# Causal mask of the diagonal score blocks in an attention kernel: a TensorE product replaced by a GpSimd select on the probabilities

## The diff under test

The fifth product on diagonal units, its two constant tiles, their load and their conversion are taken out. GpSimd instead sets the future keys of a diagonal unit to zero in `probs`, in place, behind the exponential (`drop_future`), and the value product of that unit waits for GpSimd (`mask_done`) instead of for the exponential. GpSimd issues it in its program order, two steps ahead of the diagonal unit's own step, between its other work.

```diff
-        mask_kq = sb("mask_kq", [P, P], BF16)
-        ident_bf = sb("ident_bf", [P, P], BF16)
...
+            def drop_future(g, qt):
+
+                u = LAST[qt]
+                pool.wait_ge(*front[0])
+                pool.wait_ge(exp_done, NS + g * NU + u + 1)
+                four = probs[:, u % NP_, :].rearrange("p (j n) -> p j n", j=HG)
+                nc.gpsimd.affine_select(four, four, [[0, HG], [1, P]], ALU.is_ge, 0.0, base=0,
+                                        channel_multiplier=-1).then_inc(mask_done, 1)
+                front[0] = (mask_done, g * NT + qt + 1)
+
+            drop_future(0, 0)
+
             def body(g, par, more):
-                front[0] = (q_lo_done, NTR + (g + 1) * NPJ)
                 for u, pieces in enumerate(SIDE if more else LAST_SIDE):
+                    if u + LAG in LAST:
+                        drop_future(g, LAST.index(u + LAG))
+                    elif more and u + LAG == NU:
+                        drop_future(g + 1, 0)
                     for kind, i in pieces:
                         if kind == "q":
                             add(g + 1, i)
                         elif kind == "y":
+                            pool.wait_ge(*front[0])
                             pool.wait_ge(var2, i + 1)
                             nc.gpsimd.tensor_tensor(stat2[:, i, 9:10], stat2[:, i, 8:9], mhalf[:, 0:1],
                                                     ALU.pow).then_inc(rstd2, 1)
+                            front[0] = (rstd2, i + 1)
                         elif kind == "t":
+                            pool.wait_ge(*front[0])
                             pool.wait_ge(xn2_done, i + 1)
                             nc.gpsimd.tensor_tensor(x1[:, i, :], x1[:, i, :], gbias[:, :], ALU.add).then_inc(x1_bias, 1)
+                            front[0] = (x1_bias, i + 1)
                     if more and u - HI_DELAY - 1 in PROJ_STEP:
                         remainder(g + 1, 1 - par, PROJ_STEP.index(u - HI_DELAY - 1))
...
-            act.dma_start(gtmp[:, 0, 0:P], mask_kq_d).then_inc(in_mask_kq, 16)
...
-            act.wait_ge(in_mask_kq, 16)
-            act.wait_ge(in_ident, 16)
-            nc.scalar.activation(mask_kq[:, :], gtmp[:, 0, 0:P], ACT.Copy).then_inc(masks, 1)
-            nc.scalar.activation(ident_bf[:, :], ident[:, :], ACT.Copy).then_inc(masks, 1)
...
-            act.wait_ge(masks, 1)
...
-            pe.wait_ge(masks, 2)
...
-                last = nc.tensor.matmul(b, ones_r[:, :], shift[:, qt, :, :], start=False, stop=(kt < qt))
-                if kt == qt:
-                    last = nc.tensor.matmul(b, ident_bf[:, :], mask_kq[:, :].unsqueeze(1).broadcast_to([P, HG, P]),
-                                            start=False, stop=True)
-                last.then_inc(score_ready, 1)
+                nc.tensor.matmul(b, ones_r[:, :], shift[:, qt, :, :], start=False, stop=True).then_inc(score_ready, 1)
 
             def value_product(g, par, u):
 
                 qt, kt = UNITS[u]
                 n = g * NU + u
                 ob = out_bank(qt)
-                pe.wait_ge(exp_done, NS + n + 1)
+                if kt == qt:
+                    pe.wait_ge(mask_done, g * NT + qt + 1)
+                else:
+                    pe.wait_ge(exp_done, NS + n + 1)
                 if kt == 0:
```

More of the change, by code:

```diff
@@ L169, in build @@
 def build(nc, x_d, wqa_d, wqb_d, wkva_d, wkvb_d, wo_d, gq_d, gkv_d, fw_d, fb_d, c_d, wmod_d,
-          ident_d, trig_d, tabc_d, tabs_d, mask_d, mask_kq_d, out_d):
+          ident_d, trig_d, tabc_d, tabs_d, mask_d, out_d):
     ctx = ExitStack()
@@ L286, in build @@
             sem("in_" + n) for n in ("ident", "g", "trig", "tab", "mask", "wo", "fw"))
-        in_mask_kq = sem("in_mask_kq")
-        masks = sem("masks")
+        mask_done = sem("mask_done")
         consts = sem("consts")
@@ L1245, in tables @@
     return {"ident": np.eye(P, dtype=f), "trig": np.concatenate([cos, sin], 1), "tab_cos": tab_cos, "tab_sin": tab_sin,
-            "mask": mask, "mask_kq": np.ascontiguousarray(mask[:, CH - P:].T)}
+            "mask": mask}
 _INS = ["L0_attn_hidden_states", "L0_attn_w_q_a", "L0_attn_w_q_b", "L0_attn_w_kv_a", "L0_attn_w_kv_b", "L0_attn_w_o",
```

## The computation

```python
...
    scores = jnp.einsum('bhqd,bhkd->bhqk', q, k) * scale
    causal = jnp.tril(jnp.ones((S, S), dtype=bool))
    scores = jnp.where(causal, scores, jnp.finfo(scores.dtype).min)
    attn = jax.nn.softmax(scores, axis=-1)
    out = jnp.einsum('bhqk,bhkd->bhqd', attn, v)
    out = out.transpose(0, 2, 1, 3).reshape(B, S, N_HEADS * V_DIM)
    return out @ w_o
...
    h = _layernorm(x, axis=-1) * (1 + ca) + sa
    x = x + ga * _L0_attn_ref(h, ...)
    h = _layernorm(x, axis=-1) * (1 + cb) + sb
    x = x + gb * _L0_ffn_ref(h, ...)
```

## Where the time went without the edit

| | before |
|---|---|
| time, median of 3 runs | 457.25 us (456.9 to 459.9) |
| the profiled execution: time, span | 457.34 us, 455.4 us |
| PE busy | 405.5 us (89%) |
| DVE busy | 351.2 us (77%) |
| ACT busy | 251.0 us (55%) |
| POOL busy | 190.6 us (42%) |
| chain that ended last, share of PE | 78% |
| the mask product, L886 | 40 times, first at 83.5 us, last at 425.7 us |
| its moving tile, its weights | 128x512 from `mask_kq` (bf16), `ident_bf` |

### Profiler output for the unedited kernel

One profiled execution on the slowest core, in us unless ns is written; L12 is line 12 of the kernel. 1 busy time (PEld: TensorE's weight loads), 2 busy tenths in 40 slices (PEclk: granted clock), 3 DMA queues, 4 the chain that ended last, 5 costly groups with the idle time before them and its releaser, 6 DMA issues.

```text
span 455.4 us, 9562 instructions
## 1 busy us (share of the span) xinstructions
PE 405.5 (89%) x3618; PEld 306.0 (67%) x3618; DVE 351.2 (77%) x803; ACT 251.0 (55%) x520; POOL 190.6 (42%) x151
## 2 busy tenths in 40 slices
PE   0694898999999999999999999999999999999813
PEld 0694567677777777777776777777777777777501
DVE  3517745688998688998688997788998678986667
ACT  0163466757677666676567586567587333343150
POOL 0202255968562537553447454348354211111202
PEclk9997979899999999999999999999999999999955
DMA  8990000000000000000000000000000200000002
GB/s 234 213 307 2 1 2 0 1 2 2 0 2 2 1 1 1 2 1 1 1 1 2 2 1 1 3 0 3 2 1 1 94 0 2 2 1 1 1 0 92
DMA packets 7663, 11.28 MB, mean 25 GB/s; under 512 B 2081, under 2 KB 6562, under 8 KB 7458
## 3 DMA queue, kind: packets, MB, share of 16 engines
q1 hardware_dynamic: 5282, 8.72, 6.9%
q10 hardware_dynamic: 2336, 1.97, 1.4%
HBM read 9.64 MB, written 1.05 MB: 23 GB/s over the span
## 4 chain that ended last, share of the span: by engine, by line
PE 78%; DVE 9%; issue 4%; ACT 4%; ACTq 3%; POOL 1%; DVEq 0%
PE ps L814 11%; PE ps L901 10%; PE ps L881 9%; PE ps L884 8%; PE ps L882 8%; PE ps L883 8%; PE ps L825 4%; PE ps L911 4%; PE ps L804 2%; PE ps L886 2%; PE ps L806 2%; PE ps L805 2%; ACTq L504 2%; ACT swapped L557 2%; PE ps L723 1%
## 5 line engine op out<-in xcount | busy, mean ns | idle before, releaser
L636 ACT ACTIVATE probs<-ps 128x512 f32<-128x512 f32 x180 | 106.3, 595 | 130.8 <-PE ps L884 99.0
L414 POOL TENSOR_TENSOR swapped<-swapped,tab_sin 64x512 f32<-64x512 f32 x36 | 48.2, 1339 | 127.6 <-ACT swapped L557 127.6
L1082 DVE CUSTOM_DVE_ANT_0 ps<-ps,mask 128x512 f32<-128x512 f32 (+3 forms) x160 | 77.8, 494 | 20.5 <-PE ps L814 20.2
L814 PE MATMUL ps<-k_hi,q_hi 128*128 128x512 f32 (+2 forms) x240 | 84.2, 394 | 4.2 <-ACT swapped L557 3.7
L881 PE MATMUL ps<-q_hi,k_hi 128*128 128x512 f32 x180 | 76.5, 425 | 0.5 <-ACT probs L636 0.5
L882 PE MATMUL ps<-q_lo,k_hi 128*128 128x512 f32 x180 | 71.2, 396 | 0.0
L884 PE MATMUL ps<-shift,ones_r 128*128 128x512 f32 x180 | 71.2, 396 | 0.0
L883 PE MATMUL ps<-q_hi,k_lo 128*128 128x512 f32 x180 | 71.0, 394 | 0.0
L1154 DVE TENSOR_TENSOR added<-added,probs 128x512 f32<-128x512 f32 x70 | 70.2, 1003 | 0.8
L424 POOL TENSOR_TENSOR q_lo<-q_full,q_hi 128x512 fp32r<-128x512 f32 x40 | 55.8, 1396 | 19.0 <-ACT q_hi L562 16.1
L1162 DVE RECIPROCAL rec<-ps 128x128 f32<-128x128 f32 x40 | 38.3, 956 | 29.1 <-PE ps L911 28.6
(11 more groups left out here) (157 smaller groups left out, 554.2 us busy)
## 6 DMA issues: line engine op xcount, KB each, us to landing
wqb<-in_L_attn_w_q_b_dram SPq DMA_DIRECT2D x1, 1920.0 KB, 16.9
wkvb<-in_L_attn_w_kv_b_dram SPq DMA_DIRECT2D x1, 1120.0 KB, 22.4
x<-_attn_hidden_states_dram SPq DMA_DIRECT2D x2, 512.0 KB, 6.3
wmod<-in_L_wmod_dram ACTq DMA_DIRECT2D x1, 1024.0 KB, 29.4
x<-_attn_hidden_states_dram SPq DMA_DIRECT2D x1, 1024.0 KB, 5.2
out_dram<-oT SPq DMA_DIRECT2D x4, 256.0 KB, 2.3
wo<-in_L_attn_w_o_dram SPq DMA_DIRECT2D x1, 640.0 KB, 27.5
wmod<-in_L_wmod_dram ACTq DMA_DIRECT2D x1, 512.0 KB, 7.5
```

Of the source, the lines that this page charges most:

```text
L636: nc.scalar.activation(probs[:, u % NP_, :], score_bank(u), ACT.Exp, scale=SCALE).then_inc(exp_done, 1)
L814: return nc.tensor.matmul(b[:, 0:wide], q_hi[par][:, j, qt * P:(qt + 1) * P], k_hi[:, k0:k0 + wide], start=True, stop=True)
L1082: last = V.tensor_tensor_reduce(b[:, 0:w], b[:, 0:w], mask[:, CH - w:], 1.0, LOWEST, ALU.add, ALU.max, accum_out=dst)
```

## A guess before measuring

TensorE was taken to set the pace through the five groups. From 457 us: less 10 for products, plus 10 at group boundaries, 5 at the start and about 1 elsewhere, giving 463 us; 8 times in 10 between 451 and 474.

## Measured

Slower: a run takes 2.9% more time than it did.

The changed kernel takes 472.48 us (median of 4, 471.86 to 473.27) against 458.57 us before (median of 4, 456.9 to 462.57): the ratio is 1.0291, with a 95% interval of 1.0217 to 1.0366. It is slower by about 3%. Medians are over all runs of a kernel; a few runs in a slower state are left out of the ratios.

A forecast was written before the change was run, and what follows sets the result against it.

The forecast's parts named there:

- the loss by selects in the groups: In the five groups: selects cost 10 us at four boundaries, plus about 1 us for late selects elsewhere.
- The first select behind the gate work: At the start: the first select waits in GpSimd's order behind gate work, counted as 5 us once.
- A mask product costs TensorE 0.25 us: On TensorE in diagonal units: 0.70 us over a mask product against 0.45 us without, so 0.25 us each.
- All 40 products on the path that sets the end: Through the five groups on TensorE: removing 40 mask products gains 10 us, the most the change can give.
- A select of 1.6 us that comes late at four group ends: At four group boundaries: GpSimd's addition delays a 1.6 us select; TensorE loses 2.5 us each, 10 us together.
- The faster case of the forecast: Select about half of 1.49 us, gate work over in time, boundary waits about 1 us: 451 us; faster by over 1%, 0.22.
- Two steps of room for a select inside a group: Inside a group, away from its end: about two steps of room for a select of 1.6 us with hand-over.

## Afterwards

### Why it was slower as forecast, and which terms were wrong

Main cause: the first select stood behind 11 us of gate work in GpSimd's program order, and the first value product had to wait for it. TensorE stood still for 9.33 us and then took 2.8 us longer over the next units, at the lower clock. From the first score product of the kernel to that of unit 6 (the seventh unit) that made 12.0 us of the 15.6 us by which the profiled span grew. With the product put back in the first three diagonal units alone the kernel took 458.56 us, the same as before (ratio 1.0011, 0.9979 to 1.0044); with all selects kept and the gate work issued later, 462.27 us instead of 472.48 us.

The forecast was 463 us, slower, in a range of 451 to 474 us. The direction and the range held; the point was 9.5 us too low. Two terms of its sum were both about twice too large and cancelled, which was luck: the gain (10 us; 4.5 us were measured with 37 products out) and the loss by selects in the groups (11 us; 5.7 us were measured for 37 selects without the products, 374.8 less 369.1 us from the first score product to the end). What was left is the start, at 5 us against 12.0 us, and the setup, at nothing against 2.7 us.

- The first select behind the gate work, 5 us once: the mechanism is the measured one, the size is not. It cost 12.0 us. The wait was read off a slice of the busy tenths, which shows that GpSimd was busy from 80 to 91 us but not until when. The timeline of the kernel before had it, here with the first value product:

```profile
87.28 0.43 PE L901 MATMUL ps<-probs,vst 128*32 128x128 f32 x8
...
92.69 2.95 POOL L465 TENSOR_TENSOR wo<-wo,gate_a 128x1280 f32<-128x1280 f32 x1
```

  The gate work ended at 95.64 us, 8.4 us behind the value product, before any select. In the kernel after it ended at 98.4 us, and the 2.8 us at the lower clock behind the wait were not in the sum.
- A mask product costs TensorE 0.25 us: this held. From the fourth score product to the next unit's second, TensorE took 0.70 us with the mask product and 0.51 us without it, and 0.05 us of the 0.51 us is a wait; so the product cost 0.24 us. Here is the same place in the kernel after; two products from L889 to L891, then L888 and L889:

```profile
230.94 0.39 PE L889 MATMUL ps<-q_lo,k_hi 128*128 128x512 f32 x1
...
231.39 0.40 PE L891 MATMUL ps<-shift,ones_r 128*128 128x512 f32 x1
...
231.90 0.40 PE L889 MATMUL ps<-q_lo,k_hi 128*128 128x512 f32 x1
```

- All 40 products on the path that sets the end, 10 us: this failed. With 37 products taken out and no select in their place (future keys left in), the time from the first score product to the end fell from 373.6 to 369.1 us, 4.5 us, and a group by 1.0 us instead of 2.0 us. VectorE's reads of the banks, ScalarE's swaps and the exponentials already ended last at some steps before the change, where TensorE or its weight load waited 0.2 to 0.5 us for them, and half of each group's gain went into longer waits there.
- A select of 1.6 us that comes late at four group ends, 2.5 us each: the place is right, the size is not. The select took 0.81 us in the mean and 0.64 us at that place, and TensorE waited 0.28 us for it at the end of a group. All selects of a group together cost 1.2 to 1.3 us without the product, against the 2.5 us that the forecast put at the boundary alone. The faster case of the forecast, 451 us, needed such a short select and gate work that is over in time. With the gate work issued later TensorE no longer waited for it and waited 0.3 us at most for a select, and the time was still 462.27 us, as the products were worth only half.
- Two steps of room for a select inside a group: true for most, not for the fifth tile's diagonal, whose select stands behind an addition and a remainder. TensorE waited 0.31 us there and the step lost 0.5 us.
- Not in the sum: the setup, 2.7 us longer in the profile. With the mask's load put back the first score product came at 81.30 us instead of 84.48 us; whether the load is the cause is open, as the weights `wqb`, which landed later without it, were taken up by TensorE at 21.48 us in the kernel after and only at 21.85 us in the kernel before.

So per group the change gives 1.0 us and takes 1.2 to 1.3 us. Even without the long wait at the start it is worth nothing here: 458.56 us with the product kept in the first three diagonal units.

### What to carry to other kernels

Work moved to an engine with time to spare starts when that engine's program order lets it, so look in the timeline at what stands ahead of the first instance and when it ends, not at the busy share; one late first instance cost here more (12.0 us) than 37 others together (5.7 us). A product taken off the busiest engine is worth its duration only as far as the other engines are ahead of it, and short waits for them that were already in the trace said here that they were not. Such a change is best priced by a run that takes the old work out and puts nothing in its place.

### What the runs showed of the hardware

- The select took 0.63 to 0.64 us for 128x512 in place in the 19 cases with no VectorE addition or subtraction of two SBUF tiles (SBUF is the memory that holds `probs`) beside it, and 0.97 to 1.10 us in 20 of the 21 cases with one. In the rows below it took 0.97 us at 238.52 us, with the subtraction L1056 running to 238.99 us; that subtraction took 1.81 us, a remainder on GpSimd beside it, instead of 0.68 us in the kernel before. The Trainium skill, "GPSIMD Engine Reference", Specifications, says that GpSimd shares its interfaces to SBUF with VectorE and that instructions of VectorE with two SBUF inputs contend; the trace agrees.
- On GpSimd the select by position was cheaper than plain arithmetic on the same 128x512 shape: 0.64 us, against 1.49 us for a maximum with a constant (L454) and 1.30 us for a product of two tiles (L452).
- Behind 9.3 us without a matmul the granted clock was 0.50 instead of 1.00, the lower of its two levels (1.2 of 2.4 GHz), for 6 us of dense products. With the gate work issued later TensorE stood still for 2.0 us there, and the granted clock was 0.53 for 3.4 us behind it.

The rows for the first point, of the kernel after:

```profile
237.16 1.29 POOL L421 TENSOR_TENSOR q_lo<-q_full,q_hi 128x512 fp32r<-128x512 f32 x1
237.18 1.81 DVE L1056 TENSOR_TENSOR wst_lo<-w_abs,wst_hi 96x512 fp32r<-96x512 f32 x1
...
238.52 0.97 POOL L473 TENSOR_SCALAR_AFFINE_SELECT probs<-probs 128x512 f32<-128x512 f32 x1
```
